# Where x is projected and when a group is finished, in an adaLN block with a state-space layer and a mixture of experts

### What does this kernel compute?

```python
mod = (silu(c) @ wmod)            # six rows per batch: sa, ca, ga, sb, cb, gb
h = layernorm(x) * (1 + ca) + sa
# the state-space layer on h
A = -softplus(A_log)
B_t = h @ WB.T + bB
Delta = softplus(h @ Wd.T + bd)
dA = exp(A * Delta)
dB = (dA - 1.0) / (A + EPS) * B_t
conv = cumprod(dA, axis=1); Ct = concat(ones, conv[:, :-1])
s = cumsum(dB / (Ct + EPS), axis=1)
Y = (Ct * Ct * s) @ Wo.T + bo
x = x + ga * Y
h = layernorm(x) * (1 + cb) + sb
# the experts on h: shared, and routed with the weights cw of the top 8
y = silu(h @ Ws_up) @ Ws_down + sum_e cw[:, e] * (silu(h @ W_up[e]) @ W_down[e])
x = x + gb * y
```

### Which lines change?

1. For groups 2 to 7 the first LayerNorm is no longer applied to x ahead of the projections to B and Delta. In the beginning TensorE transposes raw x (`turn_x`), and multiplies it by weights scaled with 1 + ca and centred by a matmul with I - 1/D (`centre_weights`, `project_raw`); ScalarE holds the result in `raw`. In the turn ScalarE scales it with 1/sigma of each token (`scale_B`), VectorE does so for the step size (`scaled_step`), and what sa and the biases add comes as a bias (`c_B`, `c_z`). `norm1` and `project` go out of TensorE's turns and `normalise1` and `norm1` out of ScalarE's.
2. On VectorE the moments of group g + 3 are taken in turn g, and the chain of 1/sigma of the first LayerNorm of group g + 2 alternates, operation by operation, with that of the second of group g + 1 (`both_deviations`, at step 9).
3. `finish(g)` of TensorE and VectorE stands one step later; TensorE's down product of step 32 waits and goes behind it together with that of step 33.
4. The rows of bo for batches 4 to 15 come by a store to DRAM and a load that spreads them, in place of 12 matmuls and three ScalarE copies. Loads of x stand earlier in the queue; three of the four splits of down weights stand later, the last one in turn 0. Most of the transposes without a reader ahead of the second LayerNorm go out.

```diff
         PE_NEXT = dict(state_out=4, norm2=13, affinities=14, route=24)
-        PE_AHEAD = dict(norm1=8, project_step=10, project_B=16, spread=19)
-        PE_FINISH = 33
+        PE_AHEAD = dict(project_B=19, spread=19)
+        PE_FINISH = NC + 1
-        ACT_AHEAD = dict(output_weights=13, normalise1=6, norm1=7, step_size=10, rates=18)
+        ACT_AHEAD = dict(output_weights=13, scale_B=5, step_size=6, rates=20)
-        DVE_AHEAD = dict(moments1_a=4, moments1_b=4, deviations1_a=4, deviations1_b=4, step_size_a=12, ...
-        DVE_FINISH = 34
+        DVE_AHEAD = dict(moments1_a=4, moments1_b=4, deviations=9, step_size_a=12, ...
+        DVE_FINISH = NC + 2
...
+            sync.dma_start(x_sb[:, 3], x_v[3]).then_inc(x_in[3], 16)
             for k in range(2, NP):
                 load_up(sync, k)
+                sync.dma_start(x_sb[:, k + 2], x_v[k + 2]).then_inc(x_in[k + 2], 16)
             load_down(0)
-            for k in range(3, 6):
-                sync.dma_start(x_sb[:, k], x_v[k]).then_inc(x_in[k], 16)
-            load_down(1)
             for k in range(6, G):
                 sync.dma_start(x_sb[:, k], x_v[k]).then_inc(x_in[k], 16)
-            for k in range(2, NP):
+            sync.wait_ge(gates_done, 1)
+            sync.dma_start(bo_d[4:BATCH].rearrange("b d -> d b"), mod[:, BOGA, 4:BATCH],
+                           allow_slow_non_contiguous=True).then_inc(bo_stored, 16)
+            for k in range(1, NP):
                 load_down(k)
+            sync.wait_ge(bo_stored, 16)
+            sync.dma_start(bo_rows[:, 4:BATCH].rearrange("p b d -> p (b d)"),
+                           bo_d[4:BATCH].rearrange("(o b) d -> o (b d)", o=1).broadcast_to([P, RAW_B * D])).then_inc(bo_in, 16)
...
+            def scale_B(g):
+                act.wait_ge(ln1_done, g + 1)
+                act.wait_ge(b_ps, g)
+                for t in range(TL):
+                    p = step_place(t)
+                    last = nc.scalar.activation(B_tok[:, p:p + 1], raw[:, bass.ds(g - 2, 1), p, 0:N], ACT.Copy,
+                                                scale=ln1[:, 0, t:t + 1])
+                last.then_inc(tok_done, 1)
...
+            hold_raw(2)
+            hold_xT(3)
             split(3)
+            rates(1, down_ps, delta_b[:].rearrange("p t n -> p (t n)"))
+            hold_raw(3)
             split_down(0)
-            rates(1, down_ps, delta_b[:].rearrange("p t n -> p (t n)"))
-            split_down(1)
-            for n, (k, bank) in enumerate(((3, up_ps[3]), (1, Q_ps), (2, T_ps))):
-                act.wait_ge(bo_ps, n + 2)
-                nc.scalar.copy(bo_rows[:, 4 * k:4 * k + 4].rearrange("p b d -> p (b d)"), bank[:]).then_inc(bo_done, 1)
-            act.wait_ge(wT_ps, 4)
-            nc.scalar.copy(Wo_T[:, 2:6].rearrange("p g d -> p (g d)"), up_ps[2][:])
+            act.wait_ge(wT_ps, 3)
             nc.scalar.copy(Wo_T[:, 6:8].rearrange("p g d -> p (g d)"), up_ps[0][:, N:N + 2 * D]).then_inc(wT_done, 1)
+            hold_xT(4)
+            hold_xT(5)
+            hold_raw(4)
+            hold_xT(6)
+            hold_raw(5)
             normalise_first(ln2_done, ln2, xn2, xn2_done)
+            hold_raw(6)
...
+            def centre_weights(k, bank):
+                nc.tensor.matmul(bank[:, 0:RAW_COLS], centre, scaled_W[:, k * RAW_COLS:(k + 1) * RAW_COLS],
+                                 start=True, stop=True).then_inc(centred_ps, 1)
+            def turn_x(g):
+                pe.wait_ge(x_in[g], 16)
+                need(pe, xT_done, g - 3)
+                if g == G - 1:
+                    pe.wait_ge(raw_done, 4)
                 for t in range(TL):
+                    last = nc.tensor.transpose(raw_bank(g)[:, t * P:(t + 1) * P], x_sb[:, g, t], ident[:])
+                last.then_inc(xT_ps, 1)
+            def project_raw(g):
+                pe.wait_ge(xT_done, g - 1)
+                need(pe, raw_done, {3: 1, 4: 2, 6: 3}.get(g, 0))
+                for t in range(TL):
+                    place, b = step_place(t), 2 * (g - 2) + t // (TL // 2)
+                    last = nc.tensor.matmul(raw_out(g)[:, place * (N + 1):(place + 1) * (N + 1)], xT[g % 2][:, t * P:(t + 1) * P],
+                                            centred_W[:, b * (N + 1):(b + 1) * (N + 1)], start=True, stop=True)
+                last.then_inc(raw_ps, 1)
...
-            spread_bo(3, up_ps[3])
             pe.wait_ge(sum_read, 2)
-            spread_bo(1, Q_ps)
-            spread_bo(2, T_ps)
-            keep_busy(BUSY[9], up_ps[1])
-            for i in range(10, 13):
-                pulse(i, BUSY[10], up_ps[1])
-            pe.wait_ge(bo_done, 4)
+            turn_x(4)
+            turn_x(5)
+            project_raw(4)
+            turn_x(6)
+            project_raw(5)
+            project_raw(6)
             pe.wait_ge(wT_done, 3)
             transpose_first((T_ps, up_ps[0]), lambda t: xn2[:, t], xn2_done, xn2_half, 2).then_inc(xn2_ps, 1)
-            keep_busy(BUSY[11], up_ps[1])
+            turn_x(7)
...
-                    if not last and j == ahead["norm1"]:
-                        norm1(g + 2)
-                    if not last and j == ahead["project_step"]:
-                        project(g + 2)
                     if j == PE_FINISH:
                         finish(g)
-                    if j + UP not in (NC, NC + 1) and j != NC - 1:
+                        down(*at(g, j - 1))
+                    if j + UP not in (NC, NC + 1) and j != NC - 1 and j != PE_FINISH - 1:
                         down(*at(g, j))
```

More of the change, by code:

```diff
@@ L158, in adaln_ssm_moe_kernel @@
         out_sb = sb("out_sb", [P, TL, D])
+        xn1, h1T = out_sb, fT
+        raw = sb("raw", [P, G - 2, TL, N + 1])
+        c_B = sb("c_B", [P, G])
+        c_z = sb("c_z", [P, BATCH])
+        RAW_B = BATCH - 4
+        RAW_COLS = RAW_B // 2 * (N + 1)
+        scaled_W = cw_b[:, 1, 0:2 * RAW_COLS]
+        centred_W = cw_b[:, 2, 0:2 * RAW_COLS]
+        centre = cw_b[:, 3, 0:P]
+        xT = (cw_b[:, 0, 0:GT], cw_b[:, 0, GT:2 * GT])
         def bank(name):
@@ L215, in adaln_ssm_moe_kernel @@
         tok_done = sem("tok_done")
+        scaled_done, centred_ps, centred_done, xT_ps, xT_done, raw_ps, raw_done, bo_stored, bo_in = (sem(n) for n in (
+            "scaled_done", "centred_ps", "centred_done", "xT_ps", "xT_done", "raw_ps", "raw_done", "bo_stored", "bo_in"))
         first_in, wide_done = sem("first_in"), sem("wide_done")
@@ L246, in widened, with raw_bank, raw_out @@
             return sum(c not in DIRECT for c in range(1, ch + 1))
+        def raw_bank(g):
+            return up_ps[1] if g == G - 1 else T_ps if g % 2 == 0 else Q_ps
+        def raw_out(g):
+            return up_ps[1] if g in (5, G - 1) else up_ps[3]
         def step_place(t):
@@ L426, in _ @@
             pool.wait_ge(pool_own, 6)
+            nc.gpsimd.tensor_scalar(centre, ident[:], -1.0 / D, None, ALU.add)
+            pool.wait_ge(wT_done, 1)
+            pool.wait_ge(Wd_in, 16)
+            nc.gpsimd.tensor_tensor(scaled_W.rearrange("p (b n) -> p b n", n=N + 1),
+                                    WBd_T[:].unsqueeze(1).broadcast_to([P, RAW_B, N + 1]),
+                                    mod[:, CA, 4:BATCH].unsqueeze(2).broadcast_to([P, RAW_B, N + 1]),
+                                    ALU.mult).then_inc(scaled_done, 1)
             def add_bias(g):
-                pool.wait_ge(xn1_done, TL * (g + 1))
-                pool.wait_ge(bo_done, 1 if isinstance(g, int) and g < 2 else 4)
                 if isinstance(g, int) and g < 2:
+                    pool.wait_ge(xn1_done, TL * (g + 1))
+                    pool.wait_ge(bo_done, 1)
                     if g == 0:
                         pool.wait_ge(xn1_half, 2)
+                else:
+                    pool.wait_ge(ln1_done, g + 1)
+                    pool.wait_ge(raw_done, G - 2)
+                    pool.wait_ge(bo_in, 16)
                 nc.gpsimd.tensor_tensor(x_sb[:, g].rearrange("p (h u) d -> p h u d", h=2),
@@ L521, in turn @@
                         state_out(1)
+                    if isinstance(g, int) and g == 0 and j == POOL_LAST_SPLIT:
+                        split_down(NP - 1)
                     if not last and j == POOL_BIAS:
@@ L562, in step_size, with next_step_size @@
                                      bias=minus_one[:, 0:1]).then_inc(sps_done, 1)
-            def step_size_and_B(g):
-                both = T_ps[:, 0:TL * (N + 1)].rearrange("p (t k) -> p t k", k=N + 1)
-                step_size(g, z=both[:, :, N])
+            def scale_B(g):
+                act.wait_ge(ln1_done, g + 1)
                 act.wait_ge(b_ps, g)
-                nc.scalar.copy(B_tok[:], both[:, :, 0:N]).then_inc(tok_done, 1)
+                for t in range(TL):
[3 more added lines that the diff above has]
+                last.then_inc(tok_done, 1)
+            def next_step_size(g):
+                act.wait_ge(ln1_done, g + 1)
+                for k, f in ((1, ACT.Abs), (0, ACT.Relu)):
```

(91 more changed lines are left out.)

82 lines of the change are left out of this document (44 added, 38 removed).

### Where does the old version spend its time?

The page is one execution under the profiler, slowest core; times in us unless marked ns, Lnnn a source line. Parts: engine busy times, 40 slices in busy tenths (PEclk is TensorE's granted clock), DMA queues, the critical chain, the costliest instruction groups (busy, mean ns, idle before and its releaser), DMA issues.

```text
span 447.8 us, 9464 instructions
## 1 busy us (share of the span) xinstructions
PE 438.2 (98%) x2132; PEld 351.5 (78%) x2132; DVE 378.1 (84%) x1145; ACT 371.9 (83%) x746; POOL 376.7 (84%) x308
## 2 busy tenths in 40 slices
PE   8898999999999999999999999999999999999997
PEld 6686778877887788877887888877887878888885
DVE  6998887999889988999889988999889976845444
ACT  2758799777997889777987989788987979888884
POOL 2789897988799797988889797988889798879994
PEclk8899999999999999999999999999999999999999
DMA  7890395486754976468653966469762996389840
GB/s 178 181 268 3 91 246 145 108 199 179 209 146 112 229 195 191 105 177 209 188 164 90 247 191 175 128 161 226 182 169 82 241 246 171 102 190 235 229 128 23
DMA packets 45257, 75.45 MB, mean 168 GB/s; under 512 B 14496, under 2 KB 29104, under 8 KB 45232
## 3 DMA queue, kind: packets, MB, share of 16 engines
q1 hardware_dynamic: 42288, 74.37, 64.6%
q10 hardware_dynamic: 2944, 0.80, 0.8%
HBM read 72.00 MB, written 3.15 MB: 168 GB/s over the span
## 4 chain that ended last, share of the span: by engine, by line
PE 87%; SPq 5%; ACT 2%; DVE 2%; DMA 2%; issue 1%; POOL 1%; DVEq 0%; POOLq 0%; ACTq 0%
PE down_ps L1821 13%; PE down_ps L1827 13%; PE down_ps L1822 13%; PE up_ps L1805 12%; PE up_ps L1809 12%; PE up_ps L1806 12%; PE T_ps L1638 2%; DMA stage<-in_L_ffn_W_down 2%; PE Q_ps L1718 2%; SPq L305 1%; PE T_ps L1664 1%; PE Q_ps L1704 1%; SPq L326 1%; SPq L341 1%; PE T_ps L1789 1%
## 5 line engine op out<-in xcount | busy, mean ns | idle before, releaser
L511 POOL TENSOR_TENSOR g_lo<-g_ring,g_hi 128x512 fp32r<-128x512 f32 x254 | 327.2, 1316 | 42.1 <-ACT g_hi L639 40.0
L1124 DVE TENSOR_TENSOR g_ring<-up_ps,cw_b 128x512 f32<-128x512 f32 x248 | 163.1, 683 | 41.5 <-ACT up_ps L627 23.6
L639 ACT CAST g_hi<-g_ring 128x512 fp32r<-128x512 f32 x256 | 157.1, 614 | 21.4 <-PE down_ps L1827 12.0
L627 ACT ACTIVATE up_ps<-up_ps 128x512 f32<-128x512 f32 x248 | 145.1, 585 | 1.7
L1821 PE MATMUL down_ps<-g_hi,down_lo 128*128 128x512 f32 x256 | 105.9, 414 | 0.0
L1827 PE MATMUL down_ps<-g_lo,down_hi 128*128 128x512 f32 x256 | 101.2, 395 | 0.0
L1822 PE MATMUL down_ps<-g_hi,down_hi 128*128 128x512 f32 x256 | 101.1, 395 | 0.0
L1805 PE MATMUL up_ps<-h_hi,up_lo 128*128 128x512 f32 x249 | 98.9, 397 | 0.0
L1809 PE MATMUL up_ps<-h_lo,up_hi 128*128 128x512 f32 x249 | 98.2, 395 | 0.0
L1806 PE MATMUL up_ps<-h_hi,up_hi 128*128 128x512 f32 x249 | 98.1, 394 | 0.0
L1827 PEld LDWEIGHTS down_ps<-g_lo,down_hi 128*128 128x128 f32 x256 | 48.2, 188 | 11.6 <-POOL g_lo L511 0.3
(11 more groups left out here) (347 smaller groups left out, 537.4 us busy)
## 6 DMA issues: line engine op xcount, KB each, us to landing
cw_b<-cw_d SPq DMA_DIRECT2D x246, 256.0 KB, 4.2
stage<-in_L_ffn_W_down SPq DMA_DIRECT2D x4, 512.0 KB, 6.2
x_sb<-in_L_attn_x SPq DMA_DIRECT2D x7, 256.0 KB, 6.0
out<-out_sb SPq DMA_DIRECT2D x7, 256.0 KB, 4.1
stage<-in_L_ffn_W_up SPq DMA_DIRECT2D x6, 256.0 KB, 4.8
cw_d<-cw_T SPq DMA_DIRECT2D x16, 64.0 KB, 2.1
stage<-in_L_ffn_W_up ACTq DMA_DIRECT2D x2, 256.0 KB, 6.6
cw_b<-cw_d SPq DMA_DIRECT2D x4, 128.0 KB, 3.0
```

The costliest lines, as they stand in the source:

```text
L511: nc.gpsimd.tensor_tensor(g_lo[:, half_slot(ch)], g_ring[:, place_of(ch)], g_hi[:, half_slot(ch)].bitcast(fp32), ALU.subtract).then_inc(lo ...
L627: nc.scalar.activation(up_ps[slot(ch)][:], up_ps[slot(ch)][:], ACT.Silu).then_inc(s_done, 1)
L639: nc.scalar.copy(g_hi[:, half_slot(ch)], g_ring[:, place_of(ch)]).then_inc(hi_done, 1)
L1124: nc.vector.tensor_tensor(g_ring[:, place_of(ch)], up_ps[slot(ch)][:], cw_b[:, q % SLOTS, place * GT:(place + 1) * GT], ALU.mult).then_inc ...
```

### How long did it take before?

| what | value |
|---|---|
| median of 3 runs | 451.07 us |
| the profiled execution: its time | 449.65 us |
| its span | 447.8 us |
| TensorE matmul busy | 438.2 us (98%), 2132 matmuls |
| VectorE busy | 378.1 us (84%) |
| ScalarE busy | 371.9 us (83%) |
| GpSimd busy | 376.7 us (84%) |
| chain that ended last, by engine | TensorE 87%, SyncE's queue 5%, ScalarE 2%, VectorE 2%, DMA 2% |
| up products, each of three lines | 249 recorded, mean 394 to 397 ns |
| down products, each of three lines | 256 recorded, mean 395 to 414 ns |
| transposes without a reader, L1746 | 105 recorded, 16.3 us busy |
| granted TensorE clock in 40 slices | 0.8 in the first three, 0.9 or more after |

### What did the forecast say?

TensorE, busy for all of the 50 us from 200 to 250 us, was taken as the bound. The sum was 451.1 - 8.0 - 0.6 + 1 + 1 = 444.5 us; 444.3 us was predicted, range 441.0 to 448.3.

### Did it help?

New time over old: 1.0206, so slower.

The changed kernel takes 460.14 us (3 runs, 457.38 to 460.35) against 451.07 us before. The ratio is 1.0206 with a 95% interval of 1.018 to 1.0232: slower by some 9 us, where 6.8 us less had been forecast.

A forecast was written before the change was run, and what follows sets the result against it.

The forecast's parts named there:

- Six groups lose both: 8.0 us: TensorE's turns: four transposes of xn (0.44 us) and the projection (0.89 us) leave each of six groups, 6 x 1.33 = 8.0 us saved.
- 0.1 us a turn for one switch less: TensorE's turns: turned B beside the spread saves a switch between small and large products, estimated 0.1 us per group, 0.6 in all.
- VectorE at 95%; a little waiting on it, 1 us in all: Turns: VectorE's work stays near 46 us while turns shrink to some 48.6 us; waiting costs 0.2 us a turn, 1 us in all.
- The finish one step later: I give it nothing: TensorE's turns: the later finish removes no work and TensorE has no idle time there to win back, so no gain counted.
- The beginning: a loss of 1 us: Before the turns: new TensorE work replaces unread transposes, bo's load and copies leave the path, ScalarE gets about ten copies; 1 us lost.

### Why was the prediction wrong?

**The main cause.** The largest single loss does not come from the new work itself. The change moved VectorE's loop over the turns some 26 instructions further into VectorE's program (398 instructions ahead of it before, 424 after, counted in the built programs; the body has 282 and 284). In the new place, instructions are fetched anew in every turn of the loop: 17 packets on the instruction queue between 150 and 350 us, none before. At the jump back VectorE stands idle for up to 3.5 us, falls behind, and TensorE waits for it. With the changed kernel's loop moved another 81 instructions on, the packets and the idle time were gone from the looped turns, and the three stretches around the jumps took 150.0 us in place of 154.8. With 29 instructions put ahead of the loop of the unchanged kernel, and nothing else, it took 470.07 us against 449.56, 20.5 us more. With VectorE's turns written out in place of the loop the changed kernel took 453.91 us, and its ratio to the kernel before fell from 1.0206 to 1.0056. That is 6.8 us; the profiles have 6.0 us of it in the three turns that end in a jump back. Even so the kernel was not faster than before: the other losses below ate what the change saves.

The Trainium skill bears on this, in "Runtime: NRT & Kernel Launch", "Instruction fetch mechanics": most engines hold 512 instructions, refilled in blocks of 256, and a taken branch to code outside the two held blocks waits for a fetch. By that rule a body of 282 instructions fits only when it starts early enough in a block, and this case's runs agree with it, in the 20.5 us that 29 instructions cost and in the 81 further instructions that ended the fetches. Where exactly the blocks' borders lie in these programs no trace here shows.

**"Six groups lose both: 8.0 us."** It was said that four transposes (0.44 us) and the projection (0.89 us) leave each of six turns, 1.33 us a turn. This was right. In the stretches where VectorE was not held up, a turn took 49.2 to 49.3 us against 50.6 to 51.0 before, 1.3 to 1.8 us less. The 0.1 us a turn for one switch less between small and large products cannot be told apart from that.

**"VectorE at 95%; a little waiting on it, 1 us in all."** This is the step that failed. It took VectorE's busy time for its limit and did not ask when it gets its instructions. In place of the 1 us the runs show 6.8 us for the loop's place. Its busy time hardly rose (378.1 to 378.7 us over the whole kernel); its long idle times in the turns came at one place, the loop's edge. With the turns written out, TensorE was busy for 199.3 us from 150 to 350 us and VectorE for 183.7, 92%, so VectorE's load alone would have cost next to nothing; with the loop TensorE was busy for 195.2. The pairwise chains were cheaper than the two alone, starting two operations each 0.21 us where one operation took 0.20.

**"The finish one step later: I give it nothing."** Wrong in size. It removes no work, but it puts two up products of the next group side by side, and the second waits for a bank that VectorE has not emptied yet. Alone in the kernel before, the late finish went with 2.3 us more (452.54 against 450.05 us, ratio 1.0035 to 1.0069), of which the profile has 1.5 us behind the first finish. The forecast looked for idle time to win back and not for a wait that the new order would make.

**"The beginning: a loss of 1 us."** The first router products came 4.2 us later (38.8 against 34.6 us). In two profiles where TensorE's granted clock held at 1.00 from 20 us on (one with the finish at its old steps, one with transposes put in) they came at 35.4 and 35.6 us, 0.8 and 1.0 us later than before, as was forecast. But with VectorE's turns written out, where the clock held from 20 to 36 us too, they came at 37.1 us, 2.5 us later, so the forecast of 1 us is met in two executions of three. In the changed kernel's own profile the clock was 0.50 to 0.62 from 24 to 32 us, with the new transposes and projections on the chain at about twice their time; from the first projection on this costs 2.8 to 3.0 us against the first two profiles and 1.9 us against the third. The clock had fallen behind a stretch in which TensorE was busy for 2.96 of 4 us; but it also held in another execution behind 2.79 of 4. It was assumed that real work takes the place of the transposes without a reader one for one. It does not: it waits for ScalarE, which was busy for all of those 4 us, and they did not.

**What was not in the sum at all: turn 0.** From the first router products to those of group 2 it takes 3.6 us more than before. Transposes and projections of two groups stood there, so 2.7 us less was to be expected. TensorE has three stalls there that the kernel before does not have: 2.1 us just ahead of the router of group 1, 1.8 us by a slow subtraction of VectorE, and 1.6 us at the first late finish. At the first of them VectorE's timeline is filled by the alternating chains, for 3.4 us between two of the products that TensorE needs; half of these operations and the moments ahead of them belong to group 3, which turn 0 did not have before. That these make the stall is argued from the order; no run took them away. The slow subtraction has both operands in SBUF, and took 4.22 us in place of 0.68, ending only when GpSimd's run of ten had. The split of the last down weights, 2.4 us of GpSimd's time, now stands in this turn and was suspected. With it put back ahead of the turn, and three more edits, the subtraction took 1.58 us and the stretch between the routers of groups 1 and 2 fell from 52.7 to 49.7 us, but the stretch before it grew by 2.3 us. And in a kernel that left the split in turn 0 and only had transposes put into its beginning, the subtraction took 1.56 us and the stretch 49.2. So the split is not shown to be the cause; why the subtraction is slow in some executions stays open.

On that slow subtraction, the Trainium skill says in "VectorE: DVE Perf Modes", "Two Vector instructions with no wait between them", that a Vector instruction with two SBUF inputs reads the second through an interface shared with GpSimd. The traces agree with a wait for that interface, as the subtraction took 0.68 us where it started in a pause of GpSimd, and 4.22 us beside an unbroken run, ending 0.55 us behind it. But beside another unbroken run it took 1.56 us, so a run without pauses does not by itself make it wait to the end. The division of the time between the two engines no run here isolates.

**How the sum comes out.** The terms of the forecast add up to 444.5 us; 444.3 was predicted. The forecast was 6.8 us less than before, and the two profiled spans differ by 10.6 us the other way, 17.4 us apart. (The medians differ by 9.1 us, since the profiled execution of the kernel before was 1.4 us below its median.) By place, against the forecast: 3.2 us in the beginning; 6.5 in the stretch from the first router products to those of group 2 (3.6 against -2.9, with the 0.1 us a turn); 7.0 in the four stretches behind it (1.3 against -5.7), of which 6.0 go when VectorE's loop goes; and 1.5 in the rest. That is 18.2 us, less the 1 us put down for VectorE and with the 0.2 us of the slip 17.4. This is a sum by place and not by cause: the 1.5 us in the rest have no experiment of their own, and the late finish has a part in several places.

### What carries over to other kernels?

Before pricing a change to a kernel whose engines run loops, count the instructions that it puts ahead of each loop, and look in the DMA view for packets on the instruction queue within the loop's turns: none there is a state that a few more instructions can end. Packets alone are not the loss (with the turns written out there were six, and no long gap at the turns' edges); the idle time at the jump back is. An engine whose busy time fits can still be late at one place, so look for its longest idle time, not for its share. And an order that removes no work can still put two takers of the same ring side by side; ask what each of them waits for in the new order.

### What was not expected of the hardware?

- Twenty-nine instructions that cost nothing where they stand (VectorE's first instruction at 3.8 us, 3.6 before) made the kernel 20.5 us slower, 4.0 to 6.2 us in each of four turns, through the place of a loop alone.
- The same kind of fetches cost 1.5% in the changed kernel and 4.5% in the kernel before with its loop moved. In the latter the loop jumps back four times, in the changed kernel three times, as its fifth turn stands outside the loop; and TensorE stood still a second time in each of these turns, for some 3 us. Why it did stays open.
- A subtraction of 128x512 on VectorE took 0.68 us where it started in a pause of GpSimd, and 1.56 or 4.22 us beside unbroken runs of it, with the same operands in SBUF.
- A wait of VectorE for a semaphore that is already there is not free in number: 164 of them, two to an instruction, took 5.7 us beyond the 3.6 us of waiting in which they were to hide, some 0.11 us per instruction.
- The store of 12 rows of bo to DRAM (6 KB in all) went with a stretch of some 10 us, from 28 to 38 us, in which the DMA engines moved 13 to 50 GB/s, where they had moved some 290 GB/s ahead of it. It did not show on the chain that ended last.
